# A head's work in a new order on all engines of an attention kernel, its query product divided in two

**Profiler page.** The page is one execution under the profiler, slowest core; times in us unless marked ns, Lnnn a source line. Parts: engine busy times, 40 slices in busy tenths (PEclk is TensorE's granted clock), DMA queues, the critical chain, the costliest instruction groups (busy, mean ns, idle before and its releaser), DMA issues. The chain is left out here.

```text
span 2287.2 us, 33429 instructions
## 1 busy us (share of the span) xinstructions
PE 1951.1 (85%) x10164; PEld 1633.4 (71%) x10165; DVE 1147.5 (50%) x2620; ACT 607.2 (27%) x1444; POOL 693.7 (30%) x685
## 2 busy tenths in 40 slices
PE   6679996799968999689985999999799999999910
PEld 4357775677756777577774788888699999999900
DVE  3646665466655666456664654443422222222247
ACT  1223332333323333133331111111122322322300
POOL 1231122111131111312113125540544555550066
PEclk8889997899979999699996999999899999999955
DMA  8540012511034001431013414420444444422277
GB/s 264 194 127 28 28 39 79 155 31 32 33 105 135 29 28 39 138 96 35 28 35 135 186 56 147 152 101 5 152 155 154 151 159 154 148 83 73 76 233 238
DMA packets 128661, 242.37 MB, mean 106 GB/s; under 512 B 12377, under 2 KB 55385, under 8 KB 125870
## 3 DMA queue, kind: packets, MB, share of 16 engines
q1 hardware_dynamic: 106568, 163.40, 21.6%
q0 software_dynamic: 13296, 68.17, 8.4%
q10 hardware_dynamic: 8698, 9.51, 1.4%
HBM read 155.29 MB, written 85.75 MB: 105 GB/s over the span
## 5 line engine op out<-in xcount | busy, mean ns | idle before, releaser
L657 ACT ACTIVATE probs<-ps_attn,nmx 128x128 f32<-128x128 f32 (+3 forms) x256 | 135.3, 528 | 462.2 <-DVE nmx L930 460.9
L592 POOL TENSOR_TENSOR qr_lo<-qr_full,qr_hi 128x512 fp32r<-128x512 f32 x64 | 82.3, 1286 | 485.4 <-DVE qr_hi L915 485.4
L64 PE MATMUL ps_routed<-wt_hi,h_tile_hi 128*128 x632 | 211.8, 335 | 10.5 <-DVE h_tile_lo L1723 4.9
L66 PE MATMUL ps_routed<-wt_hi,h_tile_lo 128*128 x632 | 204.7, 324 | 0.0
L65 PE MATMUL ps_routed<-wt_lo,h_tile_hi 128*128 x632 | 204.6, 324 | 0.0
L906 DVE TENSOR_TENSOR pt_lo<-ps_attn,pt_hi 128x128 fp32r<-128x128 f32 (+3 forms) x256 | 123.4, 487 | 84.0 <-ACT pt_hi L651 83.9
L608 POOL TENSOR_TENSOR xt<-xt,gated 128x512 f32<-128x512 f32 x64 | 82.3, 1286 | 262.7 <-DVE gated L989 262.7
L1629 POOL TENSOR_TENSOR wt_lo<-raw,wt_hi 128x704 fp32r<-128x704 f32 (+1 forms) x105 | 156.4, 1521 | 0.0
L1730 DVE TENSOR_TENSOR act<-silu,ps_routed 128x352 f32<-128x352 f32 x79 | 41.3, 522 | 221.7 <-PE ps_routed L66 221.7
L64 PE MATMUL ps_shared<-h_hi,gu_hi 128*128 128x512 f32 x352 | 137.9, 392 | 11.6 <-POOL gu_lo L1206 11.6
L755 PE MATMUL ps_attn<-ident,probs 128*128 128x128 f32 x640 | 109.9, 277 | 43.0 <-DVE ctx_lo L906 38.6
(11 more groups left out here) (255 smaller groups left out, 5218.0 us busy)
## 6 DMA issues: line engine op xcount, KB each, us to landing
raw<-in_w_exp POOLq DMA_DIRECT2D x14, 2176.0 KB, 9.3
head_w_in<-scratch_head_w SPq DMA_DIRECT2D x64, 384.0 KB, 3.0
scratch_xs<-zeros SPq DMA_DIRECT2D x4, 5120.0 KB, 24.3
rows_in<-scratch_xs SPq DMA_DIRECT2D x80, 256.0 KB, 2.6
scratch_y<-y SPq DMA_DIRECT2D x79, 256.0 KB, 2.0
wmod<-in_wmod ACTq DMA_DIRECT2D x6, 1024.0 KB, 7.9
scratch_head_w<-head_w SPq DMA_DIRECT2D x16, 384.0 KB, 2.6
xn<-in_x SPq DMA_DIRECT2D x5, 1024.0 KB, 6.2
```

Source lines behind the costliest of these rows:

```text
L64: nc.tensor.matmul(out, w_hi, x_hi, start=start, stop=False)
L66: return nc.tensor.matmul(out, w_lo, x_hi, start=False, stop=stop)
L592: nc.gpsimd.tensor_tensor(qr_lo[:, par, :], qr_full[:, :], r32(qr_hi[:, par, :]), ALU.subtract).then_inc(qr_lo_ready, 1)
L657: nc.scalar.activation(probs[:, par, i, 0:(i + 1) * P], ps[:, S0 + i, 0:(i + 1) * P], ACT.Exp, bias=nmx[:, par, i:i + 1], scale=SCALE, acc ...
```

**Timings so far.**

| | before |
|---|---|
| median of 3 runs | 2290.11 us (2288.64 to 2290.47) |
| profiled execution | 2289.07 us |
| its span | 2287.2 us |
| TensorE matmul busy (PE) | 1951.1 us, 85% |
| TensorE weight loads busy (PEld) | 1633.4 us, 71% |
| VectorE busy (DVE) | 1147.5 us, 50% |
| ScalarE busy (ACT) | 607.2 us, 27% |
| GpSimd busy (POOL) | 693.7 us, 30% |
| first and last context copy (L683) start | 172.2 us, 1206.4 us |

**Computes.**

```python
q_latent = x @ wq_down                       # 512 -> 192
q_content = (q_latent @ wq_up)               # 16 heads of 128
q_rope = apply_rope(q_latent @ wq_rope)      # 16 heads of 64
kv_latent = x @ wkv_down                     # 512 -> 128
k_content = (kv_latent @ wk_up)
v = (kv_latent @ wv_up)
k_rope = apply_rope(x @ wk_rope)             # shared by all heads
...
scores = jnp.einsum('bqhd,bkhd->bhqk', q, k) * scale
scores = jnp.where(causal_mask[None, None], -jnp.inf, scores)
attn = jax.nn.softmax(scores, axis=-1)
out = jnp.einsum('bhqk,bkhd->bqhd', attn, v).reshape(b, l, NH * HD)
return out @ wo
```

**Patch.** The step of a head has a new order on TensorE, ScalarE and VectorE. The function that made both query products is divided: the rope product comes first in the step, the content product just ahead of the last score tile (in a step with an output projection, ahead of the last transposes of the probabilities). On TensorE the score tiles move ahead of the transposes of the same number. VectorE's helpers are divided too, so that the reciprocal of a sum and the scaling with it, the product with the rope table, its rounding, and the low part of the content query have places of their own, and the low part of the context comes ahead of the last scaling. GpSimd's code is unchanged. In a step with a projection the first two transposes each wait for their own bank's gated tile.

```diff
--- before.py
+++ after.py
@@ -659,22 +659,30 @@
                                      accum_out=sums[:, par, i:i + 1]).then_inc(exp_done, 1)
 
             def step(b, k, j, first=False, last=False, tail=False, ending=False, out=False):
+                cur, new = j % 2, (j + 1) % 2
                 if out:
-                    for i in range(TT - 1):
-                        exps(b, k, j % 2, i)
-                    probs_high(b, k - 1, 0)
-                    probs_high(b, k - 1, 1)
-                    query_high(b, k + 1, (j + 1) % 2)
-                    probs_high(b, k - 1, 2)
-                    probs_high(b, k - 1, 3)
-                    exps(b, k, j % 2, TT - 1)
-                for i in range(0 if out else TT):
-                    if i == TT - 1 and not last:
-                        query_high(b, k + 1, (j + 1) % 2)
+                    exps(b, k, cur, 0)
+                    exps(b, k, cur, 1)
+                    for i in range(TT):
+                        probs_high(b, k - 1, i)
+                    exps(b, k, cur, 2)
+                    query_high(b, k + 1, new)
+                    exps(b, k, cur, 3)
+                else:
                     if not first:
-                        probs_high(b, k - 1, i)
+                        probs_high(b, k - 1, 0)
+                        probs_high(b, k - 1, 1)
                     if not tail:
-                        exps(b, k, j % 2, i)
+                        exps(b, k, cur, 0)
+                        exps(b, k, cur, 1)
+                    if not first:
+                        probs_high(b, k - 1, 2)
+                        probs_high(b, k - 1, 3)
+                    if not last:
+                        query_high(b, k + 1, new)
+                    if not tail:
+                        exps(b, k, cur, 2)
+                        exps(b, k, cur, 3)
                 if not first:
                     after(act, ctx_mm, at_head(b, k))
                     if j == 1:
@@ -714,18 +722,22 @@
                     if i == TT - 1:
                         ins.then_inc(normed_T, 1)
 
-            def queries(b, k, par):
-                n = at_head(b, k)
-                pe.wait_ge(head_loaded[par], n * 8 + (16 - 8 * par))
-                for bank, slot, mm, free in ((QRP, 3, qr_mm, qr_full_ready), (QC, 0, qc_mm, qc_lo_ready)):
-                    after(pe, free, n)
-                    three(nc, ps[:, bank, :], head_w[:, par, slot, :], head_w[:, par, slot + 1, :], q0_hi[:, :],
-                          q0_lo[:, :], True, False)
-
-                    nc.tensor.matmul(ps[:, bank, :], head_w[:, par, slot + 2, :], q1_hi2[:, :], start=False,
-                                     stop=False)
-                    nc.tensor.matmul(ps[:, bank, :], head_w[:, par, slot + 2, :], q1_lo[:, :], start=False,
-                                     stop=True).then_inc(mm, 1)
+            def query(b, k, par, bank, slot, mm, free):
+                after(pe, free, at_head(b, k))
+                three(nc, ps[:, bank, :], head_w[:, par, slot, :], head_w[:, par, slot + 1, :], q0_hi[:, :],
+                      q0_lo[:, :], True, False)
+
+                nc.tensor.matmul(ps[:, bank, :], head_w[:, par, slot + 2, :], q1_hi2[:, :], start=False,
+                                 stop=False)
+                nc.tensor.matmul(ps[:, bank, :], head_w[:, par, slot + 2, :], q1_lo[:, :], start=False,
+                                 stop=True).then_inc(mm, 1)
+
+            def rope_query(b, k, par):
+                pe.wait_ge(head_loaded[par], at_head(b, k) * 8 + (16 - 8 * par))
+                query(b, k, par, QRP, 3, qr_mm, qr_full_ready)
+
+            def content_query(b, k, par):
+                query(b, k, par, QC, 0, qc_mm, qc_lo_ready)
 
             def score(b, k, par, i, first):
                 n = at_head(b, k)
@@ -749,8 +761,9 @@
                     after(pe, pt_lo_ready, n * TT + (i - 1))
                 if i == 1:
                     after(pe, ctx_lo_ready, n)
-                if after_out:
-                    after(pe, gated_ready, n)
+                if after_out and i < 2:
+
+                    after(pe, gated_ready, n - 1 + i)
                 for c in range(i + 1):
                     last = nc.tensor.transpose(ps[:, TURN[i], c * P:(c + 1) * P], probs[:, par, i, c * P:(c + 1) * P],
                                                t["ident"][:, :])
@@ -788,24 +801,37 @@
                     last.then_inc(out_mm, 1)
 
             def step(b, k, j, first=False, last=False, tail=False, ending=False, out=False):
+                old, cur, new = (j - 1) % 2, j % 2, (j + 1) % 2
+                if not last:
+                    rope_query(b, k + 1, new)
+                if not tail:
+                    score(b, k, cur, 0, first)
                 if out:
-                    score(b, k, j % 2, 0, first)
-                    score(b, k, j % 2, 1, first)
+                    score(b, k, cur, 1, first)
                     project_out(b, k - 1)
-                    score(b, k, j % 2, 2, first)
-                    turn_probs(b, k - 1, (j - 1) % 2, 0, after_out=True)
-                    turn_probs(b, k - 1, (j - 1) % 2, 1)
-                    queries(b, k + 1, (j + 1) % 2)
-                    turn_probs(b, k - 1, (j - 1) % 2, 2)
-                    turn_probs(b, k - 1, (j - 1) % 2, 3)
-                    score(b, k, j % 2, 3, first)
-                for i in range(0 if out else TT):
-                    if i == TT - 1 and not last:
-                        queries(b, k + 1, (j + 1) % 2)
+                    turn_probs(b, k - 1, old, 0, after_out=True)
+                    score(b, k, cur, 2, first)
+                    turn_probs(b, k - 1, old, 1, after_out=True)
+                    turn_probs(b, k - 1, old, 2)
+                    content_query(b, k + 1, new)
+                    turn_probs(b, k - 1, old, 3)
+                    score(b, k, cur, 3, first)
+                else:
                     if not first:
-                        turn_probs(b, k - 1, (j - 1) % 2, i, after_out=(j == 1 and i == 0))
+                        turn_probs(b, k - 1, old, 0)
                     if not tail:
-                        score(b, k, j % 2, i, first)
+                        score(b, k, cur, 1, first)
+                    if not first:
+                        turn_probs(b, k - 1, old, 1)
+                    if not tail:
+                        score(b, k, cur, 2, first)
+                    if not first:
+                        turn_probs(b, k - 1, old, 2)
+                        turn_probs(b, k - 1, old, 3)
+                    if not last:
+                        content_query(b, k + 1, new)
+                    if not tail:
+                        score(b, k, cur, 3, first)
                 if not first:
                     context(b, k - 1)
                 if tail:
@@ -829,7 +855,8 @@
                                                t["ident"][:, :])
                 last.then_inc(v_T, 1)
                 pe.wait_ge(lat_lo, b * 4 + 2)
-                queries(b, 0, 0)
+                rope_query(b, 0, 0)
+                content_query(b, 0, 0)
                 pe.wait_ge(lat_lo, b * 4 + 4)
                 pe.wait_ge(kr_lo_ready, b + 1)
                 pe.wait_ge(zeros_ready, b * 2 + 2)
@@ -905,15 +932,19 @@
             def low(out, bank, hi, ready):
                 nc.vector.tensor_tensor(out, bank, r32(hi), ALU.subtract).then_inc(ready, 1)
 
-            def query_rope(b, k, par):
+            def rope_full(b, k):
                 n = at_head(b, k)
                 dve.wait_ge(qr_mm, n + 1)
                 after(dve, qr_lo_ready, n)
                 nc.vector.tensor_tensor(qr_full[:, :], ps[:, QRP, :], t["rope_q"][:, :], ALU.mult).then_inc(
                     qr_full_ready, 1)
-                after(dve, qr_full_ready, n + 1)
+
+            def rope_high(b, k, par):
+                after(dve, qr_full_ready, at_head(b, k) + 1)
                 nc.vector.tensor_copy(qr_hi[:, par, :], qr_full[:, :]).then_inc(qr_hi_ready, 1)
-                dve.wait_ge(qc_hi_ready, n + 1)
+
+            def query_low(b, k, par):
+                dve.wait_ge(qc_hi_ready, at_head(b, k) + 1)
                 low(qc_lo[:, par, :], ps[:, QC, :], qc_hi[:, par, :], qc_lo_ready)
 
             def probs_low(b, k, i):
@@ -930,50 +961,83 @@
                 nc.vector.tensor_scalar(nmx[:, par, i:i + 1], mx[:, par, i:i + 1], -SCALE, None,
                                         ALU.mult).then_inc(nmx_ready, 1)
 
+            def invert(b, k, par, i):
+                after(dve, exp_done, at_head(b, k) * TT + (i + 1))
+                nc.vector.reciprocal(rsum[:, par, i:i + 1], sums[:, par, i:i + 1]).then_inc(rsum_ready, 1)
+
             def normalize(b, k, par, i):
-
-                done = at_head(b, k) * TT
-                after(dve, exp_done, done + (i + 1))
-                nc.vector.reciprocal(rsum[:, par, i:i + 1], sums[:, par, i:i + 1]).then_inc(rsum_ready, 1)
```

(79 more changed lines are left out.)

**Forecast.** The prediction took TensorE at full granted clock as the bound: 46 us from 48 ordinary heads and 5 us from 12 projection heads, together about 50 us saved, so 2240 us, between 2222 and 2264 us.

**Effect.** The kernel now needs 3.2% less time.

The kernel took 2216.69 us after the change (median of 4 runs, 2215.46 to 2218.93) against 2289.38 us before (4 runs, 2288.19 to 2290.47): a ratio of 0.968, 95% interval 0.967 to 0.970, 72.7 us less.

A forecast was written before the change was run, and what follows sets the result against it.

The forecast's parts named there:

- TensorE sets the pace, the change can only win back its stops: In the attention stage TensorE, busy 18.57 of 20 us, sets the pace; the change can only win back or make stops.
- Both stops are covered entirely: In each head, the second transpose's 0.56 us wait for ctx_lo and the context's 0.19 us for pt_lo vanish.
- The size of the stops: Per head, 0.75 us of idle plus an estimated 0.2 us of restart after waits gives about 0.95 us saved.
- 48 ordinary heads, 46 us: Over 48 ordinary heads, about 0.95 us saved in each makes 46 us.
- 12 heads with a projection, 0.4 us each: The 12 heads that carry an output projection save perhaps 0.4 us each, 5 us together.
- The way to slower that was named: VectorE's strict order hands pt_lo or qc_lo over late, adding a stop per head: 2320 us; slower had chance 0.08.

**Why the prediction was wrong.**

The main cause of the measured 72.7 us is that the new order opened a closed ring of waits through ScalarE and VectorE that had set the pace of 10.88 us a head, and that TensorE, whose work then sets it, was given work to do at the points where it would have stopped; that gives 9.68 us. In the ring each high copy of turned probabilities stood in ScalarE's queue behind an exponential, that exponential waited for a maximum from VectorE, and the maximum stood in VectorE's queue behind the low part of the copy before. The 60 stretches between the context copies of a batch brought 57.6 of the 71.5 us by which the two profiled executions differ. With TensorE's order as changed and ScalarE and VectorE put back in their alternation (on ScalarE copy, exponential, copy, exponential; on VectorE low part, maximum, low part, maximum), the kernel took 2302.6 us, with 11.26 us a head. With only TensorE's score tiles moved ahead in the kernel before, it took 2290.2 us, a ratio of 1.000. With ScalarE's and VectorE's new orders added to that TensorE order (and the projection's steps as changed), it took 2265.3 us, with 10.58 us a head and 9.86 us for the head behind a projection. With the query product divided as well, it took 2216.7 us.

TensorE's two stops in one head of the kernel before, each with the matmul ahead of it:

```profile
743.45 0.28 PE L66 MATMUL ps_attn<-kr_hi,qr_lo 128*128 128x256 f32 x1
...
744.28 0.41 PE L755 MATMUL ps_attn<-ident,probs 128*128 128x128 f32 x2 [0.56 <-DVE ctx_lo L906]
...
750.89 0.40 PE L66 MATMUL ps_attn<-kr_hi,qr_lo 128*128 128x512 f32 x1
...
751.46 0.50 PE L764 MATMUL ps_attn<-pt_hi,v_hi 128*128 128x512 f32 x1 [0.16 <-DVE pt_lo L906]
```

- "TensorE sets the pace, the change can only win back its stops": this step failed. TensorE was busy 18.57 of 20 us, which read like the bound, but its stops were the slack of the ring. With its score tiles moved ahead and nothing else changed, the stop for ctx_lo was filled, the stop ahead of the context grew from 0.16 to 0.95 us, and a head still took 10.90 us. In the kernel after, TensorE is the bound, without a wait in the head shown.
- "Both stops are covered entirely": right. In the kernel after neither the second tile's transposes nor the context has idle time ahead of it, and the context follows the last score matmul after 0.23 us. The rows of the kernel before could not tell whether these stops count.
- The size of the stops, 0.75 us idle and 0.2 us of restart, 0.95 us a head: too small; the ordinary head became 1.20 us shorter. The idle time in brackets counts from the drawn end of the matmul before, and a matmul of 256 columns is drawn 0.28 us long where the next one follows after 0.12 us. By starts the two stops were 0.71 and 0.34 us (744.28 - 743.45 - 0.12, and 751.46 - 750.89 - 0.23), and the restart 0.10 us, together 1.15 us. The row of 0.47 us from which the restart was estimated follows transposes without any wait; the first matmul behind a wait is the one of 0.50 us. The Trainium skill's "Perfetto Trace Analysis" says, in the section "Tensor Engine Instruction (MATMUL, LD_WEIGHTS)", that the ends of TensorE's instructions are computed and not observed; the trace agrees, as successive matmul rows overlap.
- "48 ordinary heads, 46 us": 40 of the stretches between context copies are ordinary and brought 48.2 us; the other 8, the last two of each batch, brought 3.2 us. Together that is 51.4 us.
- "12 heads with a projection, 0.4 us each": 6.2 us measured, 5 us forecast.
- The term that was left out is what lies outside the heads: 2.8 us up to the first context copy, 8.5 us between the batches and 2.6 us behind the last copy, 13.9 us in all. The heads brought 57.6 us where 51 us were forecast, and this term came on top; by these numbers either miss alone would have left the time inside the range. Between two batches the 2.8 us are three parts. The output projection that ends the first of them was 1.9 us faster, at a higher granted clock (below). The projections of x at the start of the next batch, 64 matmuls and transposes, took 17.1 us where it had taken 15.8 us, at a mean granted clock of 0.82 where it had been 0.90. From the first head's query product to the first context copy it took 24.5 us where it had taken 26.7 us: before, TensorE waited 3.7 us there for the rope query's low part and 0.5 and 1.0 us for low parts of probabilities; after, it waited 2.5 us ahead of the query product of the second head and 1.0 us for qc_lo, since that head's rope product stands ahead of the first score tile. Of the first batch's 2.8 us, 1.9 us arose ahead of all changed code, where the traces differ among themselves by more than that. All this is read from the traces; none of it was tried by itself.
- The way to slower that was named, VectorE handing qc_lo or pt_lo over late from its strict order, did not come about in the changed kernel, but it is what four of the variants ran into: 0.95 us ahead of the context with TensorE's score tiles moved ahead in the kernel before, 0.63 us for qc_lo with the query undivided and ScalarE's and VectorE's orders new, 0.32 us ahead of the context with the whole query at the start of the changed step, and 1.27 us ahead of the context with the old alternation.

What stays open: how the gain divides between the parts. It has no single division, as the parts do not add up. Putting the alternation back costs 86 us, but that number holds the rope product, which then stands inside the ring, and some 17 us in the stretch with the next batch's statistics. Undoing the query's division costs 23 or 49 us by where the whole product stands, and TensorE's tile order alone brings 0. The new orders of ScalarE and VectorE on the old TensorE order were not run, and neither of these two engines' orders was changed without the other's.

**What to carry to other kernels.**

Where three engines work in a fixed order and hand tiles round, measure the pitch (the time of one turn) and look for a closed ring: go from an instruction back to what released it, or to the instruction ahead of it in its queue, until the same instruction of the turn before is reached. If the busiest engine's stops are no part of what holds that path up, a filled stop only moves; what helps is to take instructions out of the ring, here by issuing two copies in a row before the two exponentials that wait for another engine, with the other engine's order made to match. Only then is it worth laying independent work at the busiest engine's stops, and a change's cost has to be counted with what it puts into the ring as well as with what it takes out.

**What was not expected of the hardware.**

The granted clock of TensorE at the end of each batch fell at a different place. Busy time by window of the first 6 us from the last context copy on, the kernel before and then after:

```profile
366.00:372.00 6.00, 4.60 (x12) 3.65 (x13) 0.87 (x2) 2.18 (x3) 0.00 (x0) 0.53 0.01 1
```

```profile
349.00:355.00 6.00, 4.61 (x20) 3.83 (x21) 1.56 (x3) 2.18 (x3) 0.77 (x1) 1.00 0.00 1
```

The third number from the end is the granted clock: 0.53 and 1.00, that is nearly the lower level of 1.2 GHz and the full 2.4 GHz. Busy times are alike, 4.60 and 4.61 us, but 12 matmuls fit in one and 20 in the other. In the ten or eleven microseconds ahead, with the transposes of the last head and little else to do, TensorE was busy 5.37 of 10 us before and 6.17 of 11 us after, at 0.77 and 0.69: both kernels had a stretch at the lower level, but after the change it was over when the projection began. The first three groups of three matmuls of the projection took 1.45, 1.28 and 1.28 us before and 0.81, 0.69 and 0.69 us after, 1.8 us in the first batch and as much or nearly so in the others. Another dip went the other way: with the same code, the 64 matmuls and transposes at the start of the next batch took 15.8 us at a mean granted clock of 0.90 before and 17.1 us at 0.82 after. What a kernel gains in one stretch can shift a dip of the clock in the next, and the shift can give time back or cost it.
